# Paired score products, two copies moved from ScalarE to VectorE, and a four-bank late stretch in a fused cross-attention and mixture-of-experts layer

### Which function is being tuned?

```python
# x (4, 1024, 256), ctx (4, 77, 256); 16 heads of 16; E = 4 experts, top 2, inner size 688
h = layernorm(x)
q, k, v = h @ w_q + b_q, ctx @ w_k + b_k, ctx @ w_v + b_v       # split in 16 heads
attn = softmax(where(mask == 0, -1e4, (q @ k.T) * 16 ** -0.5))  # 1024 x 77 per head
x = x + tanh(g_xattn) * ((attn @ v) @ w_o + b_o)
xf = layernorm(x)
comb = top2(softmax(xf @ gate_w.T)), scaled to sum 1, as weights over 4 experts
y = sum_e comb_e * ((silu(xf @ eg_e.T) * (xf @ eu_e.T)) @ ed_e.T)
y = y + (silu(xf @ sg.T) * (xf @ su.T)) @ sd.T                  # the shared expert
out = x + tanh(g_ffn) * y
```

### What does the change do?

- Scores: `scores(i, 0)` and `scores(i, 1)` are issued together at the head of a step, `scores(i, 2)` and `scores(i, 3)` together at its second place. The exponentials of a quarter are mostly issued in one piece, and those of the last quarter always within their own step.
- The copy of the attention output `oT` and the second normalisation `xn` go from ScalarE to VectorE.
- The shared expert's chunks of the late stretch take four PSUM banks in turn, not two; the sigmoid's part has four buffers and VectorE works in place in them. The expert weights' transposes have two banks, not four, and three for expert 3.
- In the late stretch the weight groups, the routing and the one-hot products have other places; 8 weight groups lie in unit 15, not 11; the product `at_val` with the high part of the routing weight goes from VectorE to ScalarE in eight pieces.
- In step 0, the context's values are computed after the first scores, and x's transpose is ahead of the weights' transposes.

```diff
--- before.py
+++ after.py
         lg = sb("lg", [P, NT, E])
-        th = sb("th", [P, 2, UT * P])
-        ah = sb("ah", [P, 2, UT * P])
+        th = sb("th", [P, 4, UT * P])
         pro = Home(nc, rest.at, rest.at + 6144)
         hid = sb("shid", [P, FC, UT * P])
...
+        wide_f = [p_f[0], p_s[:, 2, :], p_s[:, 3, :], p_f[1]]
+
+        def bank_at(use, n):
+
+            return wide_f[use % 4] if n >= LATE else p_f[use % 2]
+
         def f_bank(n, c):
-
-            return p_f[(7 * n + c + (c >= 2)) % 2]
+            return bank_at(7 * n + c + (c >= 2), n)
 
         def d_bank(n):
-            return p_f[(7 * (n + 1) + 2) % 2]
+            return bank_at(7 * (n + 1) + 2, n + 1)
+
+        def e_bank(G):
+
+            return (p_s[:, 0, :], p_s[:, 1, :], p_t)[(G - LAST3) % 3 if G >= LAST3 else G % 2]
 
         def fill(i):
...
             e, kind, k, c0, cn = e_group(G)
-            bank = p_s[:, G % 4, :]
+            bank = e_bank(G)
             if kind == "d":
                 return (ewd[s][:, e * FC + c0:e * FC + c0 + cn, :],
...
 
         LAST3 = PER * (E - 1)
-        ONE_HOT = 25
-        TABLE = ONE_HOT + 4 * PIECES + 2
+
+        W_UNIT = {7: (5,), 8: (0, 3, 6), 9: (0, 3, 6), 10: (0, 3, 4, 6), 11: (0, 1, 3, 6), 12: (0, 1, 3, 6), 13: (0, 1, 3),
+                  14: (4, 5, 6), 15: (0, 1, 1, 1, 3, 4, 4, 5)}
+        HOT_AT = [7 * (n - LATE) + m for n, m in ((10, 1), (11, 1), (11, 4), (12, 1), (12, 4), (13, 1), (13, 4), (14, 1))]
+        SPREAD_AT = [7 * (n - LATE) + m for n, m in ((10, 4), (11, 4), (12, 0), (12, 4), (13, 0), (13, 4), (14, 0), (14, 3))]
+        TABLE = 7 * (14 - LATE) + 4
+        GROUP_AT = [7 * (n - LATE) + m for n in sorted(W_UNIT) for m in W_UNIT[n]]
 
         def groups_after(k):
 
-            early = {2: (0, 1), 5: (1, 3), 9: (3, 5), 12: (5, 6), 15: (6, 8), 18: (8, 9), 21: (9, 11)}
-            if k in early:
-                return range(*early[k])
-            g, r = divmod(k - ONE_HOT, 4)
-            if 0 <= g < PIECES:
-                at = PER + g + min(g, 3)
-                if r == 0 and g < 3:
-                    return range(at, at + 1)
-                if r == 3:
-                    return range(at + (g < 3), at + (g < 3) + 1)
-                return range(0)
-            k -= ONE_HOT + 4 * PIECES + 1
-            return range(2 * PER + 2 * k, 2 * PER + (2 * k + 2 if k < 4 else PER)) if 0 <= k < 5 else range(0)
+            return [G for G, at in enumerate(GROUP_AT) if at == k]
 
         AFTER = {G: k for k in range(7 * (NU - LATE)) for G in groups_after(k)}
 
...
 
-            def normed_2(n):
-                par = n % 2
-                act.wait_ge(s_rs2, n + 1)
-                wait(act, s_xnT, n - 1)
-                wait(act, s_xnst[par], 16 * (n // 2))
-                for t in range(UT):
-                    last = act.activation(xn[:, par, t, :], xr[:, n % XR, t, :], ACT.Identity,
-                                          bias=nb[1][:, par, t:t + 1], scale=rs[1][:, par, t:t + 1])
-                last.then_inc(s_xn, 1)
-
             def xT_copy(n):
                 act.wait_ge(s_xT, n + 1)
...
 
-            def o_copy(n):
-                act.wait_ge(s_PV, n + 1)
-                wait(act, s_Wo, n)
-                act.activation(oT[:, :, :], cols(p_m[:, :]), ACT.Copy).then_inc(s_oT, 1)
-
             def xn_copy(n):
                 act.wait_ge(s_xnT, n + 1)
...
+                wait(act, s_hid, FC * n + c - 3)
                 r = P if c < FC - 1 else FT
-                act.activation(th[0:r, c % 2, :], f_bank(n, c)[0:r, 0:UT * P], ACT.Tanh, scale=0.5).then_inc(s_th, 1)
+                act.activation(th[0:r, (FC * n + c) % 4, :], f_bank(n, c)[0:r, 0:UT * P], ACT.Tanh,
+                               scale=0.5).then_inc(s_th, 1)
 
             def h_hi(n, c):
...
                 f = fill(i)
-                if has(i - 2):
-                    o_copy(i - 2)
                 if has(i - 1):
                     t_copy(i - 1, 0)
-                    if not odd:
-                        exps(i - 1, 3, HH // 2, HH)
                 if not odd and has(i + 1) and i > 0:
                     normed(i + 1)
                 if has(i):
-                    exps(i, 0, 0, HH)
+                    exps(i, 0)
                 if f:
                     gate(n, 2 if odd else 0)
+                if has(i + 1):
+                    xT_copy(i + 1)
                 for w in weights_in(i)[0:2]:
                     w_hi(w)
-                if has(i + 1):
-                    xT_copy(i + 1)
                 if has(i - 1):
                     t_copy(i - 1, 1)
                 if f and odd:
@@ -1166,18 +1153,18 @@
                     exps(i, 1, 0, HH // 2)
                 if f and odd:
                     gate(n, 3)
+                if has(i):
+                    exps(i, 1, HH // 2)
                 if has(i + 1):
                     q_hi(i + 1)
                 if has(i - 1):
                     t_copy(i - 1, 2)
-                if has(i - 2):
-                    normed_2(i - 2)
-                if has(i):
-                    exps(i, 1, HH // 2, HH)
                 for w in weights_in(i)[2:4]:
                     w_hi(w)
                 if f and odd:
                     h_hi(n, 2)
+                if i == NU + 1:
+                    xn_hi(n + 1)
                 if f:
                     gate(n, 4 if odd else 1)
...
                 if has(i):
-                    exps(i, 2, 0, HH // 2)
+                    exps(i, 2)
                 if has(i - 2):
                     lg_copy(i - 2)
                 if has(i - 1):
                     t_copy(i - 1, 4)
-                if has(i):
-                    exps(i, 2, HH // 2, HH)
                 if f and odd:
                     h_hi(n, 3)
                     gate(n, 5)
                     h_hi(n, 4)
                 for w in weights_in(i)[4:]:
                     w_hi(w)
-                if i >= FIRST - 1 and odd:
+                if has(i):
+                    exps(i, 3)
+                if i >= FIRST - 1 and odd and i <= NU:
                     xn_hi(n + 1)
-                if has(i):
-                    exps(i, 3, 0, HH // 2)
                 if f and odd:
                     h_hi(n, 5)
-                if has(i) and not odd:
-                    exps(i, 3, HH // 2, HH)
                 if has(i + 2) and not odd:
                     normed(i + 2)
...
+
+            def shares_at(g):
+
+                act.wait_ge(s_til, g + 1)
+                if g == 0:
+                    act.wait_ge(s_weights, 1)
+                if g >= 2:
+                    act.wait_ge(s_spread, g - 1)
+                for c in range(EG):
+                    col = g * EG + c
+                    last = act.activation(at_val[g % 2][:, c, 1, :], at_til[g % 2][:, c, :], ACT.Copy,
+                                          scale=w_parts[0][:, col:col + 1].bitcast(fp32))
+                last.then_inc(s_val, 1)
 
             def extra(k):
                 if k == 0:
                     weigh()
                 for G in groups_after(k):
                     e_hi(G)
+                if k in HOT_AT:
+                    shares_at(HOT_AT.index(k))
 
             for n in range(LATE, NU):
...
                                                op0=ALU.mult, op1=ALU.add).then_inc(s_x1, 1)
+
+            def attention_out(n):
+                dve.wait_ge(s_PV, n + 1)
+                wait(dve, s_Wo, n)
+                nc.vector.tensor_copy(oT[:, :, :], cols(p_m[:, :])).then_inc(s_oT, 1)
+
+            def normed_2(n):
+                par = n % 2
+                dve.wait_ge(s_rs2, n + 1)
+                wait(dve, s_xnT, n - 1)
+                wait(dve, s_xnst[par], 16 * (n // 2))
+                for t in range(UT):
+                    last = nc.vector.tensor_scalar(xn[:, par, t, :], xr[:, n % XR, t, :], rs[1][:, par, t:t + 1],
+                                                   nb[1][:, par, t:t + 1], ALU.mult, ALU.add)
+                last.then_inc(s_xn, 1)
 
             def stats_2(n):
...
                 dve.wait_ge(s_th, FC * n + c + 1)
-                nc.vector.scalar_tensor_tensor(out=ah[0:r, c % 2, :], in0=th[0:r, c % 2, :], scalar=1.0,
-                                               in1=bank[0:r, 0:UT * P], op0=ALU.add, op1=ALU.mult).then_inc(s_ah, 1)
+                half_gate = th[0:r, (FC * n + c) % 4, :]
+                nc.vector.scalar_tensor_tensor(out=half_gate, in0=half_gate, scalar=1.0, in1=bank[0:r, 0:UT * P],
+                                               op0=ALU.add, op1=ALU.mult).then_inc(s_ah, 1)
                 dve.wait_ge(s_ah, FC * n + c + 1)
                 if c < FC - 1:
                     wait(dve, s_hlo, (FC - 1) * (n - 1) + c + 1)
-                nc.vector.tensor_tensor(hid[0:r, c, :], up, ah[0:r, c % 2, :], ALU.mult).then_inc(s_hid, 1)
+                nc.vector.tensor_tensor(hid[0:r, c, :], up, half_gate, ALU.mult).then_inc(s_hid, 1)
 
             def last_lo(n):
...
```

(203 more changed lines are left out.)

2 lines of the change are left out of this document (removed).

### What does the profiler show before the change?

How to read it: one execution, slowest core, us unless ns; L and a number is a source line. 1 busy time by engine, 2 the same in 40 slices (tenths; PEclk the granted TensorE clock), 3 DMA queues, 4 the chain that set the end, 5 groups by cost and what they waited for, 6 DMA issues and landing times.

```text
span 1007.2 us, 21837 instructions
## 1 busy us (share of the span) xinstructions
PE 914.2 (91%) x6491; PEld 804.7 (80%) x6492; DVE 552.4 (55%) x1253; ACT 497.3 (49%) x1804; POOL 464.7 (46%) x639
## 2 busy tenths in 40 slices
PE   5778889989899888889897999999999999999995
PEld 4555668768787668888895899999999999999995
DVE  4575566765765527777864444444444444444442
ACT  2798889998998732433244232222332323323221
POOL 4355465565645421336642344444444444444442
PEclk9598999999999998999999999999999999999998
DMA  5213312131221120312124122222222222222221
GB/s 167 70 56 96 100 57 79 57 104 60 83 82 42 65 84 33 120 60 92 61 77 121 28 41 42 42 36 37 41 42 42 36 38 40 42 42 36 39 39 22
DMA packets 56864, 61.73 MB, mean 61 GB/s; under 512 B 15642, under 2 KB 45183, under 8 KB 56799
## 3 DMA queue, kind: packets, MB, share of 16 engines
q1 hardware_dynamic: 42871, 43.15, 13.8%
q0 software_dynamic: 12864, 17.57, 10.9%
q10 hardware_dynamic: 1064, 0.21, 0.1%
HBM read 34.78 MB, written 25.82 MB: 60 GB/s over the span
## 4 chain that ended last, share of the span: by engine, by line
PE 69%; ACT 14%; DVE 7%; issue 5%; POOL 2%; DMA 1%; ACTq 0%; DVEq 0%; SPq 0%; POOLq 0%
PE p_s L313 25%; PE p_t L323 12%; ACT prob L1045 7%; PE p_f L1792 6%; PE p_f L1807 6%; PE p_f L337 4%; PE p_m L1692 3%; PE p_m L1750 2%; PE p_t L327 2%; PE p_m L1738 1%; PE p_m L298 1%; ACT xn L1019 1%; DVE ah L1330 1%; PE p_t L1723 1%; ACT pT L1054 1%
## 5 line engine op out<-in xcount | busy, mean ns | idle before, releaser
L204 POOL DMA_INDIRECT out_rows<-yout,add_at x67 | 107.1, 1599 | 196.7 <-DVE yout L268 196.7
L1045 ACT ACTIVATE prob<-p_s,negmax 128x77 f32<-128x77 f32 x512 | 160.7, 360 | 7.8 <-DVE negmax L1314 7.1
L275 DVE TENSOR_TENSOR hid<-p_s,sil 128x688 f32<-128x688 f32 x67 | 58.6, 875 | 164.3 <-ACT sil L242 164.3
L242 ACT ACTIVATE sil<-p_s 128x688 f32<-128x688 f32 x67 | 49.9, 745 | 193.0 <-PE p_s L313 193.0
L1792 PE MATMUL p_f<-xnT_hi,swgu_hi 128*128 128x256 f32 x352 | 109.6, 311 | 18.6 <-DVE shid L1335 11.4
L1045 ACT ACTIVATION_READ_ACCUMULATOR prob<-p_s,negmax 128x1 f32 x512 | 123.6, 243 | 0.0
L313 PE MATMUL p_s<-wgu_hi,fxT_hi 128*128 x402 | 110.9, 383 | 2.7 <-DVE hid L263 2.7
L313 PE MATMUL p_s<-wgu_lo,fxT_hi 128*128 x402 | 105.1, 370 | 0.0
L313 PE MATMUL p_s<-wgu_hi,fxT_lo 128*128 x402 | 104.5, 369 | 0.0
L823 POOL TENSOR_TENSOR prob<-prob,rinv 128x616 f32<-128x616 f32 x64 | 78.1, 1224 | 51.8 <-DVE rinv L1321 51.6
L323 PE MATMUL p_t<-wd_hi,hT_hi 128*128 x335 | 99.8, 298 | 2.3 <-DVE hT_hi L288 2.3
(11 more groups left out here) (224 smaller groups left out, 2352.6 us busy)
## 6 DMA issues: line engine op xcount, KB each, us to landing
xr<-in_x SPq DMA_DIRECT2D x16, 256.0 KB, 2.9
x_scratch<-xr SPq DMA_DIRECT2D x16, 256.0 KB, 2.0
xn_scratch<-xn SPq DMA_DIRECT2D x16, 256.0 KB, 2.1
xt_scratch<-xnT SPq DMA_DIRECT2D x16, 256.0 KB, 2.0
xin<-xt_scratch SPq DMA_DIRECT2D x16, 256.0 KB, 3.3
x1in<-x_scratch SPq DMA_DIRECT2D x16, 256.0 KB, 3.2
out_rows<-syout SPq DMA_DIRECT2D x16, 256.0 KB, 2.5
raw<-in_L_ffn_ed SPq DMA_DIRECT2D x4, 688.0 KB, 4.3
```

The lines of the kernel that those rows point to most:

```text
L204: pool.indirect_dma_start(out, bass.IndirectOffsetOnAxis(add_at[k][:, :], 0), yout[k][:, :], None, compute_op=ALU.add).then_inc(s_add, 16)
L242: act.activation(sil[:, :], p_gu[:, 0:FF], ACT.Silu).then_inc(s_sil, 1)
L275: nc.vector.tensor_tensor(hid[:, 0:FF], p_gu[:, FF:2 * FF], sil[:, :], ALU.mult).then_inc(s_hid, 1)
L1045: last = act.activation(prob[n % 2][t][:, m * PW + h * SK:m * PW + (h + 1) * SK], p_s[:, 2 * t + h // 4, col:col + SK], ACT.Exp, bias=negm ...
```

### How long did it take before?

| what | value |
|---|---|
| time, median of 3 runs | 1012.79 us (1009.71 to 1012.86) |
| the profiled execution: its time, its span | 1009.03 us, 1007.2 us |
| TensorE (PE) busy | 914.2 us, 91% |
| VectorE (DVE) busy | 552.4 us, 55% |
| ScalarE (ACT) busy | 497.3 us, 49% |
| GpSimd (POOL) busy | 464.7 us, 46% |

### Faster or slower?

Faster: a run takes 2.4% less time than it did.

The changed kernel takes 987.83 us in the median (985.7 to 989.28, 4 runs) beside 1011.25 us for the kernel before (1008.84 to 1012.86, 4 runs), a ratio of 0.9762 (0.9739 to 0.9786). It is 23.4 us faster. The profiled executions have spans of 984.8 and 1007.2 us.

A forecast was written before the change was run, and what follows sets the result against it. It took ScalarE as nearest its limit in attention, and TensorE as waiting for VectorE to free banks in the late stretch. 1012.8 - 11 (attention) - 11 (late stretch) - 2 (expert 3) gave about 988.8 us; predicted 989, range 970 to 1006 us.

The forecast's parts named there:

- Nine units of the late stretch give 11 us, and a unit should come to 15.8 us: Late stretch: with four banks TensorE runs ahead of VectorE's routing work; a unit falls from 17.0 to 15.8 us.
- the chunk's product that took 2.91 us at 394.29 us: Late stretch: cited as a place where TensorE waits for VectorE to free one of two banks.
- Expert 3's load comes earlier, 2 us: Expert 3: three groups fewer in unit 15 free the first matrix's buffer earlier; 2 us of a 4.17 us hold.
- The relief of ScalarE gives 11 us in attention: Attention: three copies and normalisations leave ScalarE, 1.8 us a unit, 29 us at most; about 0.7 us a step counted.
- the pairing: Attention, slower case: paired scores starve ScalarE at each step's head; with delayed maxima, 24 us lost, 1031 us; slower 0.09.
- VectorE's longer list: Attention, same slower case: more in VectorE's in-order list delays the score maxima; 16 steps lose 1.5 us each.

### Why was the prediction right, and which of its steps missed?

The forecast was 989 us and the measured time 987.83 us, beside 1011.25 us for the kernel before. That it came so close is in part luck. The prediction added 11 us in attention, 11 us in the late stretch and 2 us at expert 3's load, 24 us in all. The spans of the two traces differ by 22.4 us: 6.2 in attention, 11.2 in the late stretch with expert 3's first load, and 5.3 in two stretches that the prediction left out, less 0.3 at the end.

- The main cause of the gain is the late stretch, where TensorE stands less for VectorE: nine units took 143.9 us, not 155.1, half of the whole gain. In eight of them TensorE was busy for 120.8 us, as before (120.6), and its idle time fell from 15.6 to 9.8 us at the same mean granted clock, 0.97. The four banks are the largest part that a run shows: with the chunks put back on two banks and all else changed, the kernel took 994.4 us, 6.6 us more. TensorE's wait for the product h, which VectorE makes of the shared expert's two chunks while it empties their banks, was 9.9 us at 380 to 500 us before, 10.1 us with two banks put back, and gone with four. The Trainium skill says in Perfetto Trace Analysis, Matmuls, that independent groups should rotate through different PSUM banks so that eviction overlaps the next group. Both kernels rotate; these traces agree in that more banks in turn hid more of the eviction (139.1 us for eight units on two banks, 130.5 on four).
- "Nine units of the late stretch give 11 us, and a unit should come to 15.8 us", and 2 us for expert 3's load: the mechanism was right, and 13 us were forecast where the traces have 11.2. Eight units took 130.5 us, 16.3 each, against 17.0 before, though three more weight groups lay in them; the stretch from unit 14's down product to unit 15's went from 18.9 to 13.4 us. One row was misread: the chunk's product that took 2.91 us at 394.29 us is not the wait for a bank. TensorE had waited 1.85 us for h before it, and the 2.91 us are its matmuls at a lower granted clock, 0.54 at 394 to 396 us and 0.60 at 396 to 398 us.

```profile
394.29 0.55 PE L1792 MATMUL p_f<-xnT_hi,swgu_hi 128*128 128x256 f32 x1 [1.85 <-DVE shid L1335]
```

- "Expert 3's load comes earlier, 2 us": the load's issue moved from 529.08 to 505.79 us and TensorE's wait for it, 2.5 us, went, but this is not what the fewer groups in the last unit are worth. With eleven groups put back there, and none left in the unit before, the kernel took 992.19 us, 4.4 us more, although the load was still early, at 510.49 us, and held nothing. What came back was idle time of TensorE, 3.4 us and not 1.0 in the last unit, partly behind VectorE's subtraction from one of two banks, and a lower granted clock, 0.81 and not 1.00. The two were not separated by a run.
- "The relief of ScalarE gives 11 us in attention" is the step that failed in size. The fifteen steps between the output copies went from 304.2 to 298.0 us, 6.2 us (8.3 in two later traces with the same steps). With both copies put back on ScalarE the kernel took 989.67 us, 1.8 us more, which is hardly clear of noise, and the steps 301.4 us. ScalarE was busy 63.35 of 70 us, but it was not alone in setting the pace: TensorE was busy 63.51 of the same 70. Over the fifteen steps ScalarE's busy time fell by 24.2 us, and 18.0 us of them became idle time. At 200 to 340 us it waited 10.0 us for pT's transposes, where it had waited 3.6.
- The change to the steps as a whole is worth little. With the steps wholly as before and the rest changed the kernel took 990.75 us, beside 1008.06 us for the kernel before on the same chip: 17.3 us of the gain need no change to the steps. By medians the change to the steps is worth about 3 us, by the ratios, 0.9822 and 0.9762, about 6 us.
- The prediction feared the pairing, as it holds TensorE for exponentials, and VectorE's longer list. Neither came as a loss in the changed kernel, but neither fear was empty. Of the changed kernel and its six variants, the four with pairs have their first output copy at 55.9 to 57.9 us, the three with scores at four places at 53.0 to 53.9 us. And with scores at four places and both copies on VectorE the kernel took 1005.86 us (a ratio of 0.9947); with only the normalisation back on ScalarE 988.75 us (0.9806). In the first, TensorE stood 21.6 us for xn at 60 to 340 us; in the second 6.7 us. So it is the move of the second normalisation that needs the new order of a step: the pairs, with the exponentials and maxima placed after them. This last kernel, without pairs, is within 1 us of the changed kernel by medians and about 4 us by the ratios.
- Two terms were not in the sum. The start, where step 0 has a new order, gained 2.3 us: the first output copy moved from 58.2 to 55.9 us, and to 53.0 where the steps were as before. From the last output copy to unit 6's down product the time went from 18.6 to 15.6 us; there TensorE had waited 2.8 us for the low part of unit 7's rows, and an earlier split took that wait away. They made up for most of what attention and the late stretch fell short.

What was not run: step 0's order and the split of unit 7's rows each undone alone. Their shares rest on the stretches of the traces, and two traces with the same code differ by 1 to 3 us in such a stretch.

### What carries over to other kernels?

A busy share of 90% on one engine of a pipeline does not make it the only bottleneck: here TensorE was as busy, and three quarters of ScalarE's relief became idle time. Ask for what an engine would wait next once it is relieved. When work moves to an engine with room, look at what stands ahead of it in that engine's list and who waits for it; here moving the normalisation cost 17 us by medians (14 by the ratios) in one order of the scores, and in the other it went along, with the output copy, in a gain of 1.8 us. Where an engine with uneven side work evicts PSUM, more banks in turn let TensorE run ahead of it, 6.6 us here. Side work of TensorE is best spread to where it would otherwise stand: the same eleven groups in one unit, and none in the unit before, cost 4.4 us.

### What did the runs show of the hardware?

The second normalisation, 128 x 256 from SBUF with scalars, takes 401 ns on VectorE at its shortest and 1,287 ns at its longest. The long ones, eight of 32 in the changed kernel, begin just behind a GpSimd product, as in its timeline:

```profile
64.80 1.22 POOL L827 TENSOR_TENSOR prob<-prob,rinv 128x616 f32<-128x616 f32 x1
64.88 1.61 DVE L1291 TENSOR_SCALAR xn<-xr,rs,nb 128x256 f32<-128x256 f32 x2 [1.42 <-POOL nb L808]
```

The pair of instructions takes 1.61 us: the first 1.28 us, beside GpSimd's, and the second 0.4 us, alone. Others that ran beside a GpSimd split took about 0.83 us. That makes 741 ns in the mean at 200 to 340 us, against 603 ns on ScalarE in the kernel before. The Trainium skill, SBUF — State Buffer, Who interferes with whom, says that a `tensor_scalar` can run in a mode that takes both of VectorE's port pairs, one of which it shares with GpSimd, and that whichever of the two issues first then holds the shared pair and blocks the other until it is done. This trace agrees: VectorE's instruction began 0.08 us behind GpSimd's of 1.22 us and ended 0.15 us after it. The change puts the two side by side, as GpSimd goes on to its next product right after the last small one of rstd, which releases VectorE's xn.

TensorE's clock did not answer alike to like idle time. After 2.20 us of idle time in 5 us the granted clock was 0.66 in the next 5 us in the changed kernel, a mix of 1.2 and 2.4 GHz, and 1.00 in the kernel with both copies back on ScalarE. One and the same half of a down product, 15 matmuls, took 3.03 and 2.01 us. Over the eight late units, with the same code, the mean clock was 0.97 and 1.00 and the time 130.5 and 127.3 us. Differences of 1 to 3 us between kernels should not be explained without a look at that row.
